# Gate and up projections of a feed-forward layer by seven half products in place of eight

## The diff under test

Gate and up are each computed for two f tiles, two contraction halves (512 of 1024) and two token blocks of 448 at a time, by the Strassen-Winograd scheme: seven half products of 12 matmuls each take the place of eight. GpSimd makes four sums of weight quarters for each projection of a pair of f tiles; the sums of tokens are made once for each half of the tokens (`sums`, `t_make`, `t_high`) and kept in `tz` and in one quarter of `zh`. The seven results come into four PSUM banks in turn and are combined by seven additions on VectorE (`evict`) into SBUF, after a copy of the first product by ScalarE. The down projection of a pair of f tiles runs between the gate and the up products of the next pair. In self-attention the product of the second key tile leaves out the first query tile, where the probabilities are zero (the zero block of `probT` is gone). The first half of the normalized tokens is loaded at the end of `cross`. In `cross`, buffers are shared to make room, and the residual is written over its input `xb`, whose next load waits for the store. `fold` spreads the modulation weights over 128 partitions.

```diff
             def load_xb(t):
-                wait(sp, resid_ready, t.count() - 2)
-                wait_alone(sp, z_ready, t.count() - 2, passed["sp"])
+                wait_alone(sp, resid_out, (t.count() - 2) * 16, passed["sp"])
                 sp.dma_start(xb[:, t.par, :], dram["x"][bass.ds(t.index * TS, TS), :]).then_inc(xb_in[t.par], 16)
...
+            sp.wait_ge(ctT_used, NT * DC)
+            for i in range(2):
+                sp.wait_ge(zT_out, 16 * BT * (i + 1))
+                for c in range(0, DC, 2):
+                    sp.dma_start(keep["zz"][0][:, i * BT:(i + 1) * BT, :, c:c + 2].bitcast(F32),
...
-                    for n, (kt, b) in enumerate(((0, 0), (1, 0), (0, 1), (1, 1))):
-                        last = nc.tensor.matmul(ps_o[v.bi][0:2 * R, 0:S],
+                    for n, (kt, b) in enumerate(((0, 0), (1, 0), (1, 1), (0, 1))):
+                        last = nc.tensor.matmul(ps_o[v.bi][0:2 * R, kt * TS:S],
                                                 vb[:, vpar, v.blk * BT + v.bi * 2 + kt, v.head, :],
-                                                probT[:, v.u % 2, b, (1 - kt):(3 if kt == 0 else 4):(1 if kt == 0 else 3), :],
+                                                probT[:, v.u % 2, b, 2 * kt:kt + 2, :],
                                                 start=(v.head == 0 and n == 0), stop=(v.head == 1 and n == 3))
...
+        PLACE = ((0, 0), (0, 1), (1, 0), (2, 0), (2, 1), (1, 1))
+        def slot(j, u):
+            if j == 6:
+                return half_w[:, u]
+            i, h = PLACE[j]
+            return whole[i][:, u, h * KH:(h + 1) * KH, :]
+        def moving(j, u, c):
+            if j in (2, 4, 5):
+                return tz[:, (None, None, 1, None, 0, 2)[j], u, c, :]
+            t, k = ((0, 0), (0, 1), None, (1, 0), None, None, (1, 1))[j]
+            return zh[:, t * BT:(t + 1) * BT, u, k * KH + c, :]
+        A11, A12, A21, A22 = (raw[:, i, h * KH:(h + 1) * KH, :] for i in range(2) for h in range(2))
+        SOURCE = (A11, A12, s_tmp[:, 1], A21, s_tmp[:, 0], A22, A11)
+        IS_S = {2: 2, 3: 3, 4: 1, 6: 4}
+        ORDER = (0, 3, 2, 1)
...
+        def sums_of(c):
+            if c % 2 == 0:
+                return [four(gate[:, q]) for q in range(4)]
+            return [four(wd_raw[:, 0:BW]), four(wd_raw[:, BW:2 * BW]), four(tmp[:, 0]), four(tmp[:, 1])]
+        def quadrant(q, u, c):
+            t, k = q % 2, q // 2
+            return zh[:, t * BT:(t + 1) * BT, u, k * KH + c, :]
+        TS_OF = (0, 1, 3, 2)
+        t_place = lambda i, u, c: quadrant(1, u, c) if i == 1 else four(tz[:, (0, None, 1, 2)[i], u, c, :])
...
+            def combine(n, x):
+                g = lambda m: n * 8 + (4 * x + m)
+                if not (isinstance(n, int) and n == 0 and x == 0):
+                    for i in range(2):
+                        wait_alone(pool, weights.loaded[i], n * 32 + (16 * x + 16 * (HP + 1)), passed["pool"])
+                        nc.gpsimd.tensor_tensor(raw[:, i], raw[:, i], keep["ln2"][:].unsqueeze(2).to_broadcast([P, DC, P]),
+                                                ALU.mult).then_inc(weights.scaled, 1)
+                    wait(pool, weights.scaled, n * 4 + (2 * x + 2 * (HP + 1)))
+                nc.gpsimd.tensor_tensor(s_tmp[:, 0], A21, A22, ALU.add).then_inc(s_ready, 1)
+                wait(pool, s_ready, g(1))
+                nc.gpsimd.tensor_tensor(s_tmp[:, 1], s_tmp[:, 0], A11, ALU.subtract).then_inc(s_ready, 1)
+                nc.gpsimd.tensor_tensor(A21, A11, A21, ALU.subtract).then_inc(s_ready, 1)
+                if not (isinstance(n, int) and n == 0 and x == 0):
+                    wait_alone(pool, w_lo, split_count(n, x, 0), passed["pool"])
+                wait(pool, s_ready, g(3))
+                nc.gpsimd.tensor_tensor(A11, A12, s_tmp[:, 1], ALU.subtract).then_inc(s_ready, 1)
+            def sums(n, half, c):
+                out = sums_of(c)
+                if half and c < 2:
+                    for q in range(4):
+                        pool.wait_ge(zq_in[q], 32)
+                    pool.wait_ge(hid_lo, 4 * n)
+                    pool.wait_ge(wd_lo, 2 * n)
+                if not half and c == 1:
+                    pool.wait_ge(u_ready, 2)
+                wait(pool, tz_lo, 16 * half + 4 * (c - 1) if c >= 2 else 0)
+                for q in TS_OF:
+                    nc.gpsimd.tensor_tensor(out[q], quadrant(q, 0, c).bitcast(F32), quadrant(q, 1, c).bitcast(F32), ALU.add).then_inc(r_ready, 1)
...
+            def product(n, x, k, j, half, first):
+                if not (isinstance(n, int) and n == 0 and x == 0 and j in (0, 1, 5)):
+                    wait(pe, w_lo, split_count(n, x, j))
+                if j == 4:
+                    wait(pe, p1_ready, n * 2 + (x + 1))
+                else:
+                    wait(pe, ev, ev_count(n, x, (-4, -2, -1, 0, None, 1, 2)[j]))
+                fresh = first and x == 0
+                if fresh and half and j in (0, 1, 6):
+                    pe.wait_ge(zq_in[{0: 0, 1: 2, 6: 3}[j]], 32)
+                out = bank(x, k, j)
+                extra = {1: (0, 0), 3: (1, 1), 5: (1, 2), 6: (0, 1)}.get(j) if x == 0 else None
+                for c in range(KH):
+                    if fresh and j in (2, 3, 4, 5):
+                        pe.wait_ge(tz_lo, 16 * half + 4 * c + {4: 1, 3: 2, 2: 3, 5: 4}[j])
+                    for i, (u, v) in enumerate(PASSES):
+                        last = nc.tensor.matmul(out, slot(j, u)[:, c, :], moving(j, v, c), start=(c == 0 and i == 0),
+                                                stop=(extra is None and c == KH - 1 and i == 2))
+                if extra is not None:
+                    f, v = extra
+                    if j == 1:
+                        wait(pe, bs_in, n * 16 + 16)
+                        if fresh:
+                            pe.wait_ge(uT_moved if half else uT_ready, 32 if half else 6)
+                    last = nc.tensor.matmul(out, bs[:, f, :], uT[:, v, :], start=False, stop=True)
+                last.then_inc(made, 1)
+            def down(n, k):
+                wait(pe, wd_lo, n * 2 + 2)
+                wait(pe, hid_lo, n * 4 + 4)
                 for at in range(ADDS):
                     j, h = at // 2, at % 2
-                    wait(pe, added, n * JT + (at - 3))
+                    wait(pe, added, n * ADDS + (at - 3))
                     for g in range(2):
                         for i, (u, v) in enumerate(PASSES):
-                            last = nc.tensor.matmul(ps_d[(k // 2 * ADDS + at) % 4][:], hid[:, k + g, u, j * P:(j + 1) * P],
-                                                    wd[:, k + g, v, h * 512:(h + 1) * 512],
+                            last = nc.tensor.matmul(ps_d[(2 * k + at) % 4][:], hid[:, g, u, j * P:(j + 1) * P],
+                                                    wd[:, g, v, h * 512:(h + 1) * 512],
                                                     start=(g == 0 and i == 0), stop=(g == 1 and i == 2))
                     last.then_inc(down_done, 1)
-            schedule(pe, step, down)
+            def step(n, k, half):
+                for j in range(7):
+                    product(n, 0, k, j, half, False)
+                down(n - 1, 1 - k)
+                for j in range(7):
+                    product(n, 1, k, j, half, False)
+            def first(n, half):
+                if half:
+                    down(n - 1, 1)
+                else:
+                    pe.wait_ge(u_ready, 7)
+                    transpose_u(1)
+                for j in range(7):
+                    if not half and j == 1:
+                        pe.wait_ge(uT_ready, 3)
+                        transpose_u(0)
+                    product(n, 0, 0, j, half, True)
+                for j in range(7):
+                    product(n, 1, 0, j, half, False)
...
+            def evict(out, n, x, k, j, prior, base):
+                wait(dve, made, made_count(n, x, j))
+                if j < 3:
+                    wait(dve, p1_ready, n * 2 + (x + 1))
+                wait(dve, ev, ev_count(n, x, prior))
+                nc.vector.tensor_tensor(out, bank(x, k, j), base, ALU.add).then_inc(ev, 1)
+            def gates(n, k):
+                wait(dve, hid_lo, n * 4)
+                evict(gate[:, 0], n, 0, k, 1, 0, tmp[:, 0])
+                evict(gate[:, 1], n, 0, k, 2, 0, tmp[:, 0])
+                evict(gate[:, 2], n, 0, k, 3, 2, gate[:, 1])
+                evict(gate[:, 3], n, 0, k, 4, 3, gate[:, 2])
+                evict(gate[:, 1], n, 0, k, 4, 3, gate[:, 1])
+                evict(gate[:, 2], n, 0, k, 5, 4, gate[:, 2])
+                evict(gate[:, 1], n, 0, k, 6, 5, gate[:, 1])
...
+            def up(n, k):
+                wait(dve, prod_ready, n * 4)
+                wd_low(n, 0)
+                evict(tmp[:, 1], n, 1, k, 1, 0, tmp[:, 0])
+                product(n, 0)
+                low(n + 1, 0, 0)
+                evict(tmp[:, 0], n, 1, k, 2, 1, tmp[:, 0])
```

(164 more changed lines are left out.)

381 lines of the change are left out of this document (224 added, 157 removed).

## The program it belongs to

```python
x = x + xattn(layernorm(x), ctx_2048, mask)          # scores, softmax, readout
h_in = layernorm(x)
attn = causal_attention(rmsnorm(h_in, ln1_w), Wq, Wk, Wv, Wo)      # 16 heads of 64
mod = 0.1 * tanh(attn @ A)                           # A: 1024 x 16
h = rmsnorm(h_in, ln2_w)
gate_pre = h @ W_in_base.T + mod * (h @ A) @ B       # 4096 wide
up = h @ W_up_base.T                                 # 4096 wide
x = x + h_in + (silu(gate_pre) * up) @ W_down.T
```

## The kernel as it stood

| what | value |
|---|---|
| time, median of 3 runs | 2843.68 us (2841.36 to 2848.64) |
| profiled execution: its own time / its span | 2845.53 us / 2843.9 us |
| TensorE matmul busy | 2756.5 us, 97% of the span |
| TensorE weight load busy | 2454.2 us, 86% |
| VectorE busy | 1359.4 us, 48% |
| ScalarE busy | 857.6 us, 30% |
| GpSimd busy | 327.1 us, 12% |
| granted TensorE clock, mean | 0.985 |

### Profiler output for the unedited kernel

How to read it: one execution, slowest core, us unless ns; L and a number is a source line. 1 busy time by engine, 2 the same in 40 slices (tenths; PEclk the granted TensorE clock), 3 DMA queues, 4 the chain that set the end, 5 groups by cost and what they waited for, 6 DMA issues and landing times.

```text
span 2843.9 us, 39643 instructions
## 1 busy us (share of the span) xinstructions
PE 2756.5 (97%) x14104; PEld 2454.2 (86%) x14104; DVE 1359.4 (48%) x2644; ACT 857.6 (30%) x1615; POOL 327.1 (12%) x221
## 2 busy tenths in 40 slices
PE   6999997999999999999999999999999999999999
PEld 3888886998989888888888888888888888888887
DVE  4877764777767433433333333333333333333333
ACT  3555543665656311111111111112111112111120
POOL 0001011100000111111111111102111111111110
PEclk8999998999999999999999999999999999999999
DMA  7777758000100311112111111152111111111111
GB/s 248 254 239 238 238 187 266 32 23 24 44 24 1 133 61 48 46 59 65 55 45 54 53 65 53 45 239 74 67 53 45 59 53 60 53 45 60 53 60 59
DMA packets 86921, 254.40 MB, mean 89 GB/s; under 512 B 9728, under 2 KB 30128, under 8 KB 86432
## 3 DMA queue, kind: packets, MB, share of 16 engines
q1 hardware_dynamic: 81184, 227.38, 24.5%
q0 software_dynamic: 5632, 25.69, 2.5%
HBM read 219.22 MB, written 33.82 MB: 89 GB/s over the span
## 4 chain that ended last, share of the span: by engine, by line
PE 66%; issue 0%; DVE 0%
PE ps_g L1082 22%; PE ps_u L1091 22%; PE ps_d L1106 21%; PE ps_g L1070 1%; PE ps_d L1062 0%; DVE out_acc L1171 0%
## 5 line engine op out<-in xcount | busy, mean ns | idle before, releaser
L1082 PE MATMUL ps_g<-z_first,w 128*128 128x448 f32 x3072 | 647.1, 366 | 1.5 <-PEq L680 1.5
L1091 PE MATMUL ps_u<-z_first,w 128*128 128x448 f32 x3072 | 646.1, 365 | 0.0
L1082 PEld LDWEIGHTS ps_g<-z_first,w 128*128 128x128 f32 x3072 | 578.1, 188 | 51.3 <-issue 1.6
L1106 PE MATMUL ps_d<-wd,hid 128*128 128x512 f32 x2688 | 615.9, 390 | 4.1 <-issue 4.1
L1091 PEld LDWEIGHTS ps_u<-z_first,w 128*128 128x128 f32 x3072 | 576.5, 188 | 48.9
L1106 PEld LDWEIGHTS ps_d<-wd,hid 128*128 128x128 f32 x2688 | 504.4, 188 | 109.2 <-issue 4.7
L663 POOL TENSOR_TENSOR w_raw<-w_raw,ln 128x1024 f32<-128x1024 f32 x146 | 277.5, 1904 | 1950.1 <-DMA w_raw<-in_w_in 1623.4
L1158 DVE TENSOR_TENSOR prod<-gate,ps_u 128x448 f32<-128x448 f32 x128 | 79.5, 621 | 853.5 <-PE ps_u L1091 852.6
L1171 DVE TENSOR_TENSOR out_acc<-ps_d,out_acc 128x512 f32<-128x512 f32 x448 | 309.6, 691 | 269.6 <-PE ps_d L1106 269.6
L1128 ACT ACTIVATE gate<-ps_g 128x448 f32<-128x448 f32 x128 | 69.7, 544 | 931.9 <-PE ps_g L1070 931.9
L1133 ACT ACTIVATE hid<-prod 128x448 fp32r<-128x448 f32 x128 | 74.0, 578 | 572.2 <-DVE prod L1158 572.2
(11 more groups left out here) (135 smaller groups left out, 2476.7 us busy)
## 6 DMA issues: line engine op xcount, KB each, us to landing
w_raw<-in_w_in SPq DMA_DIRECT2D x65, 512.0 KB, 3.3
w_raw<-in_w_up SPq DMA_DIRECT2D x65, 512.0 KB, 4.4
wd_raw<-in_w_down SPq DMA_DIRECT2D x65, 512.0 KB, 3.3
ctT_raw<-in_ctxT SPq DMA_DIRECT2D x64, 375.0 KB, 6.9
ctx_raw<-in_ctx SPq DMA_DIRECT2D x40, 512.0 KB, 7.9
zT_dram<-zT POOLq DMA_DIRECT2D x16, 896.0 KB, 5.3
xa<-in_x SPq DMA_DIRECT2D x16, 448.0 KB, 8.3
xb<-in_x SPq DMA_DIRECT2D x16, 448.0 KB, 7.3
```

The source lines that it names most:

```text
L1082: nc.tensor.matmul(ps_g[b][:, 0:BW], gu[:, k % 2, 0, u, c, :], z(v, c), start=(c == 0 and i == 0), stop=False)
L1091: last = nc.tensor.matmul(ps_u[b][:, 0:BW], gu[:, k % 2, 1, u, c, :], z(v, c), start=(c == 0 and i == 0), stop=(c == DC - 1 and i == 2))
L1106: last = nc.tensor.matmul(ps_d[(k // 2 * ADDS + at) % 4][:], hid[:, k + g, u, j * P:(j + 1) * P], wd[:, k + g, v, h * 512:(h + 1) * 512], ...
```

## Forecast, written ahead of the run

The prediction took TensorE to set the pace where the change acts. From 2844 us it took 156 (loop), 15 and 18 (attention, early load) and added 48, giving 2703, rounded up to 2706 us; range 2680 to 2750.

## Timing with the edit

Run time went down by 3.4%.

The changed kernel takes 2748.01 us (median of 4 runs, 2743.67 to 2750.37) against 2842.52 us before in the same session. The ratio is 0.9662, 95% interval 0.9643 to 0.9682: faster by 3.4%. It was predicted at 2706 us.

A forecast was written before the change was run, and what follows sets the result against it.

The forecast's parts named there:

- The loop sheds 768 matmuls, 156 us, all on TensorE's path: In the loop over 32 pairs of f tiles, 768 fewer matmuls save 156 us, a pair taking about 54 us.
- VectorE's and GpSimd's added work stays hidden in the loop: In the steady loop, VectorE's near 36 us and GpSimd's 15 us fit within a pair's 54 us.
- The sums of tokens cost about 25 us at the start and 15 at the change of halves: Token sums in both halves: about 6 us a chunk in a chain, near 25 us first, about 15 us second.
- a danger to the loop: In each pair, VectorE falls behind, stretching 54 to 61 us, kernel about 2930 us; slower by over 0.3% had chance 0.03.
- A lower clock at the restart and the tail of the last down projection cost 8 us more: Restarting at a lower clock and the last down projection waiting for VectorE's tail add some 8 us.
- Attention gains 15 us by less zero work and 18 us by the early load: Self-attention: 0.12 us less in each of 128 units, 15 us; loading tokens early removes 18 us of waits.
- the forecast had 48: Added outside the steady loop: 48 us for token sums, restart at a lower clock and the last down projection's wait.
- rounding up: Whole kernel: 2703 us raised to 2706 us for small waits between more and shorter products.

The follow-up runs named there:

- the eighth product: The changed kernel with the last of the seven products made twice into the same bank; 2892.32 us in one run.

## Review

### Why the prediction was right in direction and 42 us too low

The forecast was 2706 us, range 2680 to 2750; the measured 2748.01 us lies near the range's upper end. The main cause of the outcome is TensorE's shorter loop: a pair of f tiles fell from 58.94 to 54.30 us, 32 times 4.64 = 148.5 us. Attention gave 23.6 us more. Against it stand 77 us more at the places where the loop starts, changes its tokens and ends, 52.6 of them for the sums of tokens.

- **"The loop sheds 768 matmuls, 156 us, all on TensorE's path": right in mechanism, a little too large.** It gave 148.5 us. The missing part is a pace: 12 matmuls on the sums in `tz` take 2.48 us, 12 on operands in the tokens' buffer 2.44. With all products on the tokens a pair took 54.06 us, and 32 times 58.94 - 54.06 is 156 us. That nothing else sets the pace was shown by putting 24 matmuls back into each pair: it grew by 4.88 us.
- **"VectorE's and GpSimd's added work stays hidden in the loop": right.** No wait stands before the down matmuls or the products of a full pair; VectorE's 34.7 us of 54 came near the estimate (36), GpSimd's 17.8 us somewhat above it (15).
- **"The sums of tokens cost about 25 us at the start and 15 at the change of halves": this step failed in size.** With the sums left out the two places took 34.8 and 17.8 us less, 52.6 in all. The forecast put a chunk's chain at 6 us; that GpSimd's sums compete with VectorE it counted only as a danger to the loop. An operation that takes VectorE 0.62 us alone takes 1.54 us beside GpSimd's additions, so a chunk took over 9 us: VectorE's four chunks and four splits of the first weights at the start of ffn, 19.7 us of operations at their pace alone, lasted 43.3 us with 1.0 us of waiting. With the additions moved from GpSimd to VectorE, which so had half as many operations more, both places became shorter, by 5.7 and 6.0 us.
- **"A lower clock at the restart and the tail of the last down projection cost 8 us more": too small, and partly another cause; 24 us came.** Without any sums the start of ffn took 68.7 us with 53.2 us of steady matmul work in it (17.2 for up, twice 18.0 for gate), where before it was 65.2 with 59.8. The copies of the modulation, which once ran behind a row of 24 gate matmuls, now come ahead of the first product: 7.4 us of wait and a first product of 4.25 us. The change of halves without sums took 120.4 us for 108.6 us of work, where before it was 120.1 for 117.9, with 3.8 us of wait for VectorE's last low parts before a down projection (the profile calls it "issue", but the down starts as they end), a wait that comes again at the end of the kernel, with 1.3 us for a weight split and 4.4 us in three short waits for evictions.
- **"Attention gains 15 us by less zero work and 18 us by the early load": right in kind, too large, and the 18 us rest on a misread line.** It gained 23.6 us. With the full width put back it lost 11.0 us: four matmuls take 0.38 us in place of 0.47, so 0.09 a unit where 0.12 was forecast. The 17.7 us of waiting for tokens were those of the matmuls, 13.3, and those of the weight loads, 4.4, added up, and the 10.9 us beside them were the longest of these waits, 10.7 us, seen a second time. So 13.3 us could go, not 18 of 28.6, and a wait of 8.07 us for the weights' split, which the wait for tokens had covered, took the place of the longest. What the early load gave otherwise was not forecast: 12.6 us remain, no run isolates them, and 8.0 of them lie between the stage's first matmul and its first product of probabilities and values (32.1 us before, 24.1 after). The next weights reach GpSimd in that stretch at 460.3 us in place of 472.5.

The sum by what was measured: 2843.9 - 148.5 - 23.6 + 76.6 = 2748.4, the span. The 76.6 us are what start, change of halves and end took above their steady work, 50.3 + 29.6 + 10.6, less the same before, 5.4 + 2.2 + 6.3. Of the 76.6 us, 52.6 are the sums and 24 are clock, tail and the modulation's copies. Of the miss of 42 us, 29 are these (the forecast had 48), 9 attention's and 8 the loop's, less 3 us that the forecast had added by rounding up. Four terms erred the same way, so the range held only narrowly: the measured time is 2 us inside its upper end, and one of the four executions, 2750.37 us, lies beyond it.

### What to carry to other kernels

A scheme of seven products for eight gives the eighth nearly in full where TensorE is the only limit (here 148.5 us of 156), but its operand sums are serial work at each point where the operands change: price that chain for itself, and overlap it with matmuls that don't need it. Don't take an operation's duration from a stretch where GpSimd rests if the new code runs both engines on SBUF at once; splitting such work between them can end later than VectorE alone, as it did here by 5.7 and 6.0 us. And when a wait is taken away, ask what it had covered: here the next wait was already 8 us long.

### What the hardware showed that was not expected

**VectorE and GpSimd take turns.** A 448-column operation of VectorE with both inputs in SBUF takes 0.62 us alone and 1.54 us beside GpSimd's additions, which themselves take 1.2 us alone and 1.5 us beside VectorE. VectorE's operations with one input in PSUM are not touched. In the full loop of the kernel after, GpSimd and VectorE run together at 1368.8 us (timeline):

```profile
1368.76 1.30 POOL L1148 TENSOR_TENSOR s_tmp<-s_tmp,w_raw 128x512 f32<-128x512 f32 x1
```

```profile
1368.83 0.69 DVE L1400 TENSOR_TENSOR out_acc<-ps_d,out_acc 128x512 f32<-128x512 f32 x1 [0.67 <-PE ps_d L1228]
1370.06 2.33 DVE L1363 TENSOR_TENSOR wd<-wd_raw,wd 128x1024 fp32r<-128x1024 f32 x1 [0.53 <-ACT wd L1271]
...
1378.08 1.22 DVE L1363 TENSOR_TENSOR wd<-wd_raw,wd 128x1024 fp32r<-128x1024 f32 x1
```

The addition from PSUM (line 1400) keeps its 0.69 us. The split of `wd` (line 1363), with both inputs in SBUF, takes 2.33 us when it meets GpSimd's next operation, which started 0.04 us earlier and took 1.29 us, and 1.22 us when GpSimd is idle. The Trainium skill, "SBUF — State Buffer", section "SBUF: two separate sides", says that the two engines share a pair of ports by an exclusive lock for a whole instruction, which concerns VectorE's operations with two SBUF inputs against GpSimd's that read SBUF. The rows agree with it: 0.62 against 1.54 us for two SBUF inputs, 0.69 us unchanged with one in PSUM.

The turns are not always even. With the additions moved to VectorE, its first seven operations of the chain at the start of ffn ran at their pace alone, and GpSimd's one operation that started 0.26 us before them took 5.23 us where 1.3 is usual:

```profile
929.67 5.23 POOL L1153 TENSOR_TENSOR w_raw<-w_raw,s_tmp 128x512 f32<-128x512 f32 x1
```

```profile
929.93 2.22 DVE L1447 TENSOR_TENSOR gate<-z_first 128x448 f32<-128x448 f32 x4
```

This row fits a lock for the whole instruction only if GpSimd did not have it from its start, and starts on GpSimd are rough in the profile. What decides which engine gives way is not shown here.

**The clock after a wait.** The windows of the kernel after at the start of ffn (busy time and count of each engine, then granted clock, DMA share, GB/s):

```profile
950.00:960.00 10.00, 0.00 (x0) 0.00 (x0) 9.90 (x10) 2.47 (x5) 8.23 (x6) 0.50 0.00 0
960.00:970.00 10.00, 0.00 (x0) 0.00 (x0) 9.90 (x10) 3.00 (x6) 6.76 (x4) 0.50 0.00 0
970.00:980.00 10.00, 9.30 (x39) 8.49 (x40) 2.68 (x5) 4.00 (x7) 0.00 (x0) 0.81 0.84 321
```

TensorE does nothing for 20 us and its granted clock is 0.50, which is 1.2 GHz; the 12 matmuls of the next product took from 971.21 to 974.87, 3.7 us in place of 2.48. This restart so cost 1.2 us beyond its idle time.

**Matmuls on `tz` are slower than on the tokens' buffer**, 2.48 us against 2.44 for 12. An operand in `tz` is contiguous, one in the tokens' buffer lies in four pieces of 112 columns 7,168 bytes apart. It is not that the values are sums: the fourth of the seven products works on a sum that is kept in the tokens' buffer, and takes 2.44 us (the row at 1339.09 us in the result's timeline; the next starts at 1341.53). Nor is it the buffer alone: with the eighth product, two products on `tz` just behind the wait at the start of ffn took 2.43 us each (the next matmul starts at 978.27 us), at a granted clock of 1.00:

```profile
973.41 2.59 PE L1210 MATMUL ps_x<-tz,w 128*128 128x448 f32 x12
975.84 2.59 PE L1210 MATMUL ps_y<-tz,w 128*128 128x448 f32 x12
```

The cause stays open. With all products on the tokens' buffer the difference was gone, and 0.24 us a pair with it.
